# Moving projections, output and transposes next to the products with the values, in two 16-head attention stages

## The chip, the cores and the metric

The kernel runs on one core of a Trainium2 chip. The metric is the device time of one execution in microseconds. A core has TensorE (PE in the rows, its weight loads PEld), VectorE (DVE), ScalarE (ACT), GpSimd (POOL) and the queue SP, which starts the DMA transfers. Every engine works through its own instructions strictly in order and waits on semaphores that the others raise.

## The reference

A chain of eight blocks on a 2048 x 128 input (4 batches of 512 positions), each followed by a residual addition and a layer norm. Two of the eight hold plain multi-head attention with 16 heads of 8 columns, and the change lies in these two alone:

```python
q, k, v = (split_heads(x @ W) for W in (Wq, Wk, Wv))      # 16 heads of 8 columns
scores = einsum('bhqd,bhkd->bhqk', q, k) / sqrt(8)         # 512 x 512 for each head and batch
attn = softmax(scores)
out = einsum('bhqk,bhkd->bhqd', attn, v) @ Wo
```

## The kernel before

Each of the two stages (`headwise_softmax_stage`) takes 16 steps: 4 batches by 4 groups of 4 heads. A step has 16 units: 4 tiles of 128 queries by 4 heads. All engines walk through the same list of positions, `positions`, one unit at a time, and each engine's queue is written out by hand from the same unit number `u`.

For a unit at position p:

- TensorE makes the scores of 128 queries against 512 keys in one of three banks (`scores`, L663). It may do so when the maximum of three positions earlier is done.
- VectorE takes the negated row maximum of the bank (`maximum`, L800) and puts it into a column of the tile `shift`.
- 21 positions later TensorE makes the same scores turned round, keys by queries, with the maximum already subtracted (`scores_by_key`, L673), and ScalarE takes the exponential (L746).
- For every fourth unit (u = 3, 7, 11, 15), three positions behind that, TensorE makes the four heads' products with the values (`values`, L684). These use all 128 rows of the array, where the scores use 32.

How the maximum gets into the turned scores: the 16 maxima of a step are rounded to the format of the products (`rest_of_shift`, L806, a copy into `max_hi`), the difference to the rounded value is put into a second column (L808), TensorE transposes the four tiles of `shift` (L712, kind "shift"), and VectorE adds the result to the queries of the step (L824, `shifted`). The turned scores of a step begin at unit 5 of the next step and wait for that addition.

Four more things happen once a step and share one bank, `w_bank`, one after the other. The list `WORK` says at which unit TensorE makes them and for which step: the projection k and the projection q of the next step (L652), v once for every batch, that is every fourth step (L649), and the output y of three steps earlier (L717). After k or q ScalarE writes a rounded copy (`round_`, L729), and VectorE the rest (`rest`, L794), which frees the bank. ScalarE copies v (L739) and y (L770). GpSimd multiplies the sums of the values with the inverse row sums (L782) and adds the copied output to x (L786). The inverse row sums pass through DRAM: ScalarE's copy of the sums (L764), DMA out and in, VectorE's reciprocal (L832), DMA out and in.

On every engine the unit's own instruction comes first (scores, exponential, maximum), and what is due once a step at that unit stands behind it. On TensorE the values stand ahead of the entry of `WORK`.

Of the kernel before, what the change touches and what calls it, by code (L numbers as in the profile page):

```python
# [9 lines left out]
ALU = mybir.AluOpType  # L10
# [232 lines left out]
GROUPS = 4  # L243
UNITS = 16
# [9 lines left out]
def paired_softmax_stage(nc, m):  # L254
# [34 lines left out]

    WORK = ((0, 1, "k", 1), (1, 0, "v0", 1), (1, 1, "q0", 1), (2, 1, "y", -1), (3, 0, "v1", 1), (3, 1, "q1", 1))  # L290
    PERIODS = GQ_PAIRS // 2

    def work_at(d, place):
        step, at = divmod(d, 4)
        for period, where, what, ahead in WORK:
            n = step + ahead
# [260 lines left out]
HW_STEPS = GROUPS * B  # L557
# [4 lines left out]
def headwise_softmax_stage(nc, m, weights, split_q, y_scale, sums_dram, inverse_dram):  # L562
# [18 lines left out]
    shift = lambda n: part(m.tmp3, n % 2).rearrange("p (t h c) -> p t h c", t=NT, h=4)  # L581
# [5 lines left out]
    max_hi = m.max_hi[:]  # L587
# [5 lines left out]
    split = lambda i: m.split[("k8", split_q)[i]]  # L593


    WORK = ((2, "shift", -1), (5, "k", 1), (8, "q", 1), (10, "v", 1), (13, "y", -3))
    uses = [("k", 0), ("q", 0), ("v", 0)]
    for step in range(HW_STEPS + 4):
        for _, what, ahead in WORK:
            n = step + ahead  # L600
# [2 lines left out]
                    uses.append(("v", n // GROUPS))  # L603
            elif 0 <= n < HW_STEPS:
                uses.append((what, n))
    positions = range((HW_STEPS + 4) * UNITS)

    with stage(nc, "weights_in ones_set shift_zeroed work_ps k_rounded q_rounded k_done q_done v_done shift_added y_done "
                   "s_ready max_done lo_step shift_ready st_ready exp_done pv_done o_done sums_out sums_in "
# [9 lines left out]
        def wait_work(eng, what, n):  # L619
            eng.wait_ge(s["work_ps"], uses.index((what, n)) + 1)  # L620
# [23 lines left out]
        def _(pe):  # L644
# [31 lines left out]
            def values(n, t):  # L676
                if t == 0:
                    pe.wait_ge(s["v_done"], batch(n) + 1)
                    if n:
                        pe.wait_ge(s["o_done"], n)  # L680
                first = UNITS * n + 4 * t
                pe.wait_ge(s["exp_done"], first + 4)
                for h in range(4):
                    last = nc.tensor.matmul(o_bank[rows(h), :], v_of(batch(n))[:, t, 4 * group(n) + h, :], pT(first + h),  # L684
                                            start=t == 0, stop=t == NT - 1)
                last.then_inc(s["pv_done"], 1)
# [4 lines left out]
            for p in positions:  # L691
# [6 lines left out]
                if 0 <= i < HW_SLOTS and i % 4 == 3:  # L698
                    values(i // UNITS, i % UNITS // 4)
                for at, what, ahead in WORK:  # L700
                    n = step + ahead
# [18 lines left out]
        @block.scalar  # L720
        def _(act):
            nc.scalar.preload_act_table_set("natural_log_exp_and_others")

            def round_(i, n):
                what = "kq"[i]
                wait_work(act, what, n)
                if n:
                    act.wait_ge(s[("k_done", "q_done")[i]], n)
                nc.scalar.activation(rounded(i), w_bank, ACT.Identity, scale=split(i)[:, 0:1],  # L729
                                     bias=split(0)[:, 2:3] if i == 0 else 0.0)\  # L730
                    .then_inc(s[("k_rounded", "q_rounded")[i]], 1)

            def copy_values(b):
                wait_work(act, "v", b)
                if b >= 2:
                    act.wait_ge(s["pv_done"], NT * GROUPS * (b - 1))
                else:
                    act.wait_ge(s["ones_set"], 1)
                nc.scalar.copy(v_of(b)[:, :, :, 0:8], w_bank.rearrange("p (t h c) -> p t h c", t=NT, h=16))\  # L739
                    .then_inc(s["v_done"], 1)  # L740

            def exponential(i):
                act.wait_ge(s["st_ready"], i + 1)
                if i >= 8:
                    act.wait_ge(s["pv_done"], (i - 8) // 4 + 1)
                nc.scalar.activation(pT(i), st_bank(i), ACT.Exp).then_inc(s["exp_done"], 1)  # L746

            round_(0, 0)
            round_(1, 0)
            copy_values(0)  # L750
            for p in positions:
                step, u = divmod(p, UNITS)
                if 0 <= p - HW_LAG < HW_SLOTS:
                    exponential(p - HW_LAG)
                if u in (5, 9) and step + 1 < HW_STEPS:
                    round_((5, 9).index(u), step + 1)
                if u == 10 and step + 1 < HW_STEPS and (step + 1) % GROUPS == 0:
                    copy_values((step + 1) // GROUPS)
                n = step - 2
                if u == 8 and 0 <= n < HW_STEPS:  # L760
                    act.wait_ge(s["pv_done"], NT * (n + 1))
                    if n >= 3:
                        act.wait_ge(s["scaled_done"], n - 2)
                    nc.scalar.copy(oT(n), o_bank).then_inc(s["o_done"], 1)  # L764
                n = step - 3
                if u == 14 and 0 <= n < HW_STEPS:
                    wait_work(act, "y", n)
                    if n >= 2:
                        act.wait_ge(s["y_added"], n - 1)
                    nc.scalar.activation(y_sb(n), w_bank, ACT.Identity, scale=y_scale).then_inc(s["y_done"], 1)  # L770
# [17 lines left out]
        @block.vector  # L788
        def _(dve):
            def rest(i, n):  # L790
                dve.wait_ge(s[("k_rounded", "q_rounded")[i]], n + 1)
                if i == 0 and n >= 3:
                    dve.wait_ge(s["st_ready"], UNITS * (n - 2))
                nc.vector.scalar_tensor_tensor((kT, qT)[i](n), w_bank, split(i)[:, 1:2], rounded(i), ALU.mult, ALU.add)\  # L794
                    .then_inc(s[("k_done", "q_done")[i]], 1)

            def maximum(p):
                n, u = divmod(p, UNITS)
                dve.wait_ge(s["s_ready"], p + 1)
                nc.vector.tensor_reduce(shift(n)[:, u // 4, u % 4, 0:1], s_bank(p), AX.X, ALU.max, negate=True)\  # L800
                    .then_inc(s["max_done"], 1)

            def rest_of_shift(n):
                by_unit = lambda c: shift(n)[:, :, :, c]
                dve.wait_ge(s["max_done"], UNITS * (n + 1))
                nc.vector.tensor_copy(max_hi, by_unit(0)).then_inc(s["lo_step"], 1)  # L806
                dve.wait_ge(s["lo_step"], n + 1)
                nc.vector.tensor_tensor(by_unit(1), by_unit(0), max_hi, ALU.subtract).then_inc(s["shift_ready"], 1)  # L808

            rest(0, 0)  # L810
            rest(1, 0)
            dve.wait_ge(s["shift_zeroed"], 2)
            for p in positions:
                step, u = divmod(p, UNITS)
                if u == 0 and 0 <= step - 1 < HW_STEPS:
                    rest_of_shift(step - 1)
                if p < HW_SLOTS:
                    maximum(p)
                n = step - 1
                if u == 3 and 0 <= n < HW_STEPS:  # L820
                    wait_work(dve, "shift", n)
                    if n >= 2:
                        dve.wait_ge(s["st_ready"], UNITS * (n - 1))
                    nc.vector.tensor_tensor(shifted(n), qT(n), w_bank, ALU.add).then_inc(s["shift_added"], 1)  # L824
                if u in (6, 10) and step + 1 < HW_STEPS:
                    rest((6, 10).index(u), step + 1)
                n = step - 3
                if u == 2 and 0 <= n < HW_STEPS:
                    dve.wait_ge(s["sums_in"], 16 * (n + 1))
                    if n >= 2:  # L830
                        dve.wait_ge(s["inverse_out"], 16 * (n - 1))
                    nc.vector.reciprocal(inverse_of(n), sums_of(n)).then_inc(s["inverse_done"], 1)  # L832
# [1009 lines left out]
def build(nc, a, first=1, stages=99):  # L1842
    with ExitStack() as held:
# [76 lines left out]
        if first <= 6 <= stages:  # L1920
            load_columns(nc, [(m.s[:], m.x[:]), (m.cols[:, 0:5], a["l2f_cols"])])
            headwise_softmax_stage(nc, m, a["l2f_attn"], "q2", 1.0, sums_dram, inverse_dram)
            norm_stage(nc, m, m.x, m.h, 1e-6, weight=m.cols[:, 1:2], bias=m.cols[:, 2:3], add=m.cols[:, 0:1], copy=m.x)
            router_stage(nc, m, "double", a["l2f_wr"], scratch)
            experts_stage(nc, m, ExpertShape("gelu"), a["l2f_experts"], 0, scratch)
            norm_stage(nc, m, m.x, m.x, 1e-6, weight=m.cols[:, 3:4], bias=m.cols[:, 4:5])
            norm_stage(nc, m, m.x, m.x, 1e-5, residual=m.s, copy=m.h)
        if first <= 7 <= stages:
            headwise_softmax_stage(nc, m, a["l3a_attn"], "q3", (S / (S - 1.0)) ** 0.5 / D, sums_dram, inverse_dram)
            norm_stage(nc, m, m.x, m.x, 1e-5)  # L1930
# [200 lines left out]
```

## Time and profile before

| | us |
|---|---|
| median of three runs | 4742.36 (4738.89 to 4750.62) |
| the profiled execution | 4756.3 |
| its span | 4754.3 |
| TensorE busy | 3872.9 (81%) |
| VectorE busy | 2878.1 (61%) |
| ScalarE busy | 2276.1 (48%) |
| GpSimd busy | 1706.4 (36%) |

The two stages with 16 heads take from about 3822 to 4128 us and from about 4420 to 4706 us of the span. Busy times of TensorE contain the latency of pipelined products, so a busy TensorE is not one at its limit. The granted clock is the share of TensorE's full 2.4 GHz.

### The profile page before, as it was taken

To read this page: it belongs to the slowest core of one execution; us is meant where nothing else is said; L and a number is where in the kernel's file an instruction comes from. 1 tells how busy PE (TensorE), PEld (TensorE's weight loads), DVE (VectorE), ACT (ScalarE), POOL (GpSimd) and SP (SyncE) were. 2 spreads that over 40 slices of the span, in tenths; PEclk is the share of its full clock that TensorE was granted. 3 is DMA by queue.
4 is the path that set the end of the run, shared out by engine and by line. 5 is a ranking of instruction groups with operands and counts; after the bars stand their busy time and mean duration, and the time that the engine had idled before them with its cause. 6 is when DMAs were issued, how large, how long until landed. Compare 5 with 4: busy or idle time off the path is not lost. (4 is left out here: it accounts for less than half of the span.)

```text
span 4754.3 us, 71622 instructions
## 1 busy us (share of the span) xinstructions
PE 3872.9 (81%) x22038; PEld 2283.4 (48%) x22038; DVE 2878.1 (61%) x5941; ACT 2276.1 (48%) x5164; POOL 1706.4 (36%) x1765
## 2 busy tenths in 40 slices
PE   4899688996889968899686767758869979788796
PEld 2455464555645556455572333332247723266232
DVE  3677576775767757577574555543346567456684
ACT  1555455554555545555453242341134446477464
POOL 0788227882278822788220000001112201122111
PEclk7999898998999989899898989979989979799797
DMA  0111111111111111111112212111100000011000
GB/s 35 47 37 36 41 73 46 36 37 42 73 47 36 36 42 73 45 37 37 42 73 83 69 35 80 65 51 37 37 28 1 1 28 6 14 74 49 17 7 14
DMA packets 85869, 198.03 MB, mean 42 GB/s; under 512 B 28704, under 2 KB 32544, under 8 KB 74656
## 3 DMA queue, kind: packets, MB, share of 16 engines
q1 hardware_dynamic: 85536, 194.02, 12.8%
q8 instruction: 156, 2.56, 0.2%
q14 instruction: 177, 1.45, 0.1%
HBM read 126.45 MB, written 1.97 MB: 27 GB/s over the span
## 5 line engine op out<-in xcount | busy, mean ns | idle before, releaser
L1187 POOL TENSOR_TENSOR x<-x,tmp 128x512 f32<-128x512 f32 x200 | 269.0, 1345 | 1685.3 <-DVE tmp L1176 924.0
L481 POOL TENSOR_TENSOR by_head<-by_head,small 128x128 f32<-128x128 f32 (+3 forms) x1024 | 781.0, 795 | 208.8 <-DVE small L510 208.8
L438 ACT ACTIVATE by_head<-psum,small 128x128 f32<-128x128 f32 (+3 forms) x1024 | 536.3, 535 | 633.9 <-DVE small L506 633.9
L1028 PE MATMUL psum<-h_parts,w_parts 128*128 128x512 f32 x2016 | 521.7, 400 | 80.1 <-DVE w_parts L1120 80.1
L506 DVE TENSOR_REDUCE small<-psum 128x1 f32<-128x128 f32 (+3 forms) x1024 | 430.6, 483 | 204.0 <-PE psum L363 203.0
L1028 PEld LDWEIGHTS psum<-h_parts,w_parts 128*128 128x128 f32 x2016 | 391.0, 194 | 167.2 <-DVE w_parts L1120 83.2
L373 PE MATMUL psum<-const,by_head 128*128 128x128 f32 x2560 | 382.7, 276 | 97.8 <-ACT gates L445 66.9
L373 PEld LDWEIGHTS psum<-const,by_head 128*128 128x128 f32 x2560 | 278.4, 141 | 285.0 <-issue 241.6
L1104 ACT ACTIVATE tmp<-psum 128x512 f32<-128x512 f32 x320 | 191.6, 599 | 455.5 <-PE psum L1028 232.2
L1028 PE MATMUL psum<-parts,w_parts 128*128 128x512 f32 x1248 | 350.2, 400 | 56.3 <-DVE parts L1125 54.5
L1156 DVE TENSOR_TENSOR tmp<-tmp,psum 128x512 f32<-128x512 f32 x320 | 219.3, 685 | 277.2 <-ACT tmp L1104 269.2
L800 DVE TENSOR_REDUCE tmp<-psum 128x1 f32<-128x512 f32 x512 | 326.2, 682 | 96.7 <-PE psum L663 96.7
L1125 DVE TENSOR_TENSOR parts<-tmp,parts 128x512 fp32r<-128x512 f32 x416 | 324.1, 787 | 73.4 <-ACT parts L1084 72.4
L746 ACT ACTIVATE by_head<-psum 128x512 f32<-128x512 f32 x512 | 284.3, 601 | 158.9 <-PE psum L673 157.1
L358 PE MATMUL psum<-big,p 64*128 64x128 f32 (+3 forms) x2048 | 350.7, 461 | 3.5 <-ACT by_head L438 2.9
L470 POOL TENSOR_TENSOR tmp<-tmp,positions 128x512 f32<-128x512 f32 x192 | 245.1, 1276 | 208.1 <-DMA tmp<-tmp 207.8
L1028 PEld LDWEIGHTS psum<-parts,w_parts 128*128 128x128 f32 x1248 | 228.5, 189 | 132.7 <-DVE parts L1125 86.3
L1084 ACT CAST parts<-tmp 128x512 fp32r<-128x512 f32 x416 | 256.2, 616 | 22.3 <-DVE tmp L1156 19.3
L501 DVE TENSOR_TENSOR tmp<-tmp,positions 128x512 f32<-128x512 f32 x192 | 202.9, 1057 | 88.1 <-ACT tmp L432 88.1
L344 PE MATMUL psum<-h,w 128*128 128x512 f32 x384 | 210.5, 631 | 39.4 <-ACT gates L426 17.8
L510 DVE RECIPROCAL small<-small 128x1 f32<-128x1 f32 x1024 | 138.7, 156 | 158.6 <-ACT by_head L438 158.2
L673 PE MATMUL psum<-h_parts,parts 32*128 32x512 f32 x512 | 205.3, 504 | 18.9 <-DVE h_parts L824 14.7
(244 smaller groups left out, 6992.6 us busy)
## 6 DMA issues: line engine op xcount, KB each, us to landing
gates<-gates_by_expert SPq DMA_DIRECT2D x53, 1024.0 KB, 5.5
tmp<-tmp SPq DMA_DIRECT2D x768, 64.0 KB, 2.0
gates<-l1a_decays_dram SPq DMA_DIRECT2D x20, 1024.0 KB, 4.9
w<-l0f_experts_dram SPq DMA_DIRECT2D x36, 384.0 KB, 3.0
w<-l1a_attn_dram SPq DMA_DIRECT2D x22, 384.0 KB, 3.3
w<-l0f_attn_dram SPq DMA_DIRECT2D x4, 1408.0 KB, 6.2
hb<-h SPq DMA_DIRECT2D x22, 256.0 KB, 3.6
h<-x SPq DMA_DIRECT2D x20, 256.0 KB, 2.3
```

The costliest lines, as they stand in the source:

```text
L358: nc.tensor.matmul(s_bank(2 * p + c), qT(n, stack(p))[rows(c), tile(p) * P:(tile(p) + 1) * P], kT(n)[rows(c), 0:width(p)], start=True, sto ...
L373: last = nc.tensor.transpose(t_bank(u)[:, t * P:(t + 1) * P], probs(u)[:, t * P:(t + 1) * P], m.ident[:])
L438: nc.scalar.activation(probs(u), s_bank(u), ACT.Exp, bias=neg_max(u), accum_out=row_sum(u))\
L470: nc.gpsimd.tensor_tensor(turned(i), turned(i), table(1 if i == 0 else 3), ALU.mult)\
L481: nc.gpsimd.tensor_tensor(probs(u), probs(u), row_inv(u).to_broadcast([P, width(u // 2)]), ALU.mult)\
L506: nc.vector.tensor_reduce(neg_max(u), s_bank(u), AX.X, ALU.max, negate=True).then_inc(s["max_done"], 1)
L746: nc.scalar.activation(pT(i), st_bank(i), ACT.Exp).then_inc(s["exp_done"], 1)
L800: nc.vector.tensor_reduce(shift(n)[:, u // 4, u % 4, 0:1], s_bank(p), AX.X, ALU.max, negate=True)\
L1028: ins = nc.tensor.matmul(bank, w_part(a, slot, name, f), values(b), start=first and i == 0, stop=last and i == 2)
L1084: nc.scalar.copy(hidden_part(0, k), hidden(k)).then_inc(s["hidden_rounded"], 1)
L1125: nc.vector.tensor_tensor(hidden_part(1, k), hidden(k), hidden_part(0, k), ALU.subtract)\
L1187: nc.gpsimd.tensor_tensor(acc, acc, part(c), ALU.add).then_inc(s["acc_done"], 1)
```

## The change

The entries of `WORK` move to the units in which TensorE also makes the products with the values, directly behind them: transposes of the maxima from unit 2 to 3, k from 5 to 7, q from 8 to 11, y from 13 to 15; v goes from 10 to 13. What ScalarE and VectorE do with the results moves along, y's copy into unit 0 of the following step, and the list of positions gets one more. The copy that rounds the maxima becomes a multiplication by 1.0 with the same operands.

```diff
-    WORK = ((2, "shift", -1), (5, "k", 1), (8, "q", 1), (10, "v", 1), (13, "y", -3))
+    WORK = ((3, "shift", -1), (7, "k", 1), (11, "q", 1), (13, "v", 1), (15, "y", -3))
-    positions = range((HW_STEPS + 4) * UNITS)
+    positions = range((HW_STEPS + 4) * UNITS + 1)
 # ScalarE
-                if u in (5, 9) and step + 1 < HW_STEPS:
-                    round_((5, 9).index(u), step + 1)
-                if u == 10 and step + 1 < HW_STEPS and (step + 1) % GROUPS == 0:
+                if u in (8, 12) and step + 1 < HW_STEPS:
+                    round_((8, 12).index(u), step + 1)
+                if u == 14 and step + 1 < HW_STEPS and (step + 1) % GROUPS == 0:
                     copy_values((step + 1) // GROUPS)
-                n = step - 3
-                if u == 14 and 0 <= n < HW_STEPS:
+                n = step - 4
+                if u == 0 and 0 <= n < HW_STEPS:
                     wait_work(act, "y", n)
 # VectorE
-                nc.vector.tensor_copy(max_hi, by_unit(0)).then_inc(s["lo_step"], 1)
+                nc.vector.tensor_scalar(max_hi, by_unit(0), 1.0, None, ALU.mult).then_inc(s["lo_step"], 1)
-                if u == 3 and 0 <= n < HW_STEPS:
+                if u == 4 and 0 <= n < HW_STEPS:
                     wait_work(dve, "shift", n)
-                if u in (6, 10) and step + 1 < HW_STEPS:
-                    rest((6, 10).index(u), step + 1)
+                if u in (8, 12) and step + 1 < HW_STEPS:
+                    rest((8, 12).index(u), step + 1)
```

## Rows read from the trace of the kernel before

**Rows 1.** The page's forty slices: granted clock of TensorE in tenths.
```profile
PEclk7999898998999989899898989979989979799797
```

**Rows 2.** Windows: stretch, busy us (instructions) of each engine, clock, DMA, GB/s.
```profile
3833.60:4088.48 254.88, 228.83 (x1124) 79.68 (x1124) 206.30 (x344) 161.04 (x295) 31.95 (x26) 0.88 0.03 6
```

**Rows 3.** Timeline of VectorE and GpSimd: start, length, what. First stage.
```profile
3865.35 0.18 DVE L806 CAST max_hi<-tmp 128x16 fp32r<-128x16 f32 x1
3878.95 0.18 DVE L806 CAST max_hi<-tmp 128x16 fp32r<-128x16 f32 x1
...
3914.23 1.27 POOL L786 TENSOR_TENSOR x<-x,tmp 128x512 f32<-128x512 f32 x1 [5.57 <-ACT tmp L770]
3914.36 1.18 DVE L806 CAST max_hi<-tmp 128x16 fp32r<-128x16 f32 x1
3929.13 1.18 DVE L806 CAST max_hi<-tmp 128x16 fp32r<-128x16 f32 x1
3943.90 1.18 DVE L806 CAST max_hi<-tmp 128x16 fp32r<-128x16 f32 x1
3961.74 1.18 DVE L806 CAST max_hi<-tmp 128x16 fp32r<-128x16 f32 x1
...
4006.03 1.18 DVE L806 CAST max_hi<-tmp 128x16 fp32r<-128x16 f32 x1
4026.44 1.18 DVE L806 CAST max_hi<-tmp 128x16 fp32r<-128x16 f32 x1
```

**Rows 4.** Groups of one step (3915.67 to 3930.44); then 13 roundings' min/median/max in ns.
```profile
L800 DVE TENSOR_REDUCE tmp<-psum 128x1 f32<-128x512 f32 x17 | 10.9, 681 | 1.5 <-PE psum L663 1.5
L794 DVE SCALAR_TENSOR_TENSOR parts<-psum,const,h_parts 128x512 fp32r<-128x512 f32 x2 | 1.5, 746 | 0.0
...
L806 DVE CAST max_hi<-tmp x13: 1172/1177/1184, 3899.6 to 4088.5; 128x16 fp32r<-128x16 f32 x13
```

**Rows 5.** Timeline of all engines in one undisturbed step, units 2 to 6.
```profile
3915.67 1.88 DVE L800 TENSOR_REDUCE tmp<-psum 128x1 f32<-128x512 f32 x3
3915.91 0.63 PE L712 MATMUL psum<-const,tmp 128*128 128x128 f32 x4 [0.71 <-DVE tmp L808]
3916.46 0.50 PE L663 MATMUL psum<-parts 32*128 32x512 f32 x1
...
3916.89 1.06 PE L684 MATMUL psum<-by_head,gates 128*32 128x512 f32 x8
...
3917.89 0.50 PE L663 MATMUL psum<-parts 32*128 32x512 f32 x1
...
3918.16 0.68 DVE L824 TENSOR_TENSOR h_parts<-parts,psum 128x512 fp32r<-128x512 f32 x1
...
3919.31 1.12 PE L652 MATMUL psum<-x,w 128*128 128x512 f32 x2
3919.42 0.60 ACT L746 ACTIVATE by_head<-psum 128x512 f32<-128x512 f32 x1 [0.37 <-PE psum L673]
...
3920.37 0.49 PE L663 MATMUL psum<-parts 32*128 32x512 f32 x1
...
3920.48 0.78 ACT L729 ACTIVATE h_parts<-psum,const 128x512 fp32r<-128x512 f32 x1 [0.46 <-PE psum L652]
...
3920.90 0.69 DVE L800 TENSOR_REDUCE tmp<-psum 128x1 f32<-128x512 f32 x1 [0.86 <-PE psum L663]
```

**Rows 6.** Timeline: two products in a row; v's wait. Windows: clock after it, and at the end.
```profile
314.92 1.88 PE L342 MATMUL psum<-tmp,w 128*128 128x512 f32 x4
316.64 0.82 PE L373 MATMUL psum<-const,by_head 128*128 128x128 f32 x6
...
3955.66 1.16 PE L649 MATMUL psum<-w,x 128*128 128x128 f32 x8 [1.85 <-DVE parts L794]
...
4018.00:4020.00 2.00, 2.00 (x14) 1.11 (x17) 0.59 (x1) 1.02 (x2) 0.00 (x0) 0.85 0.04 4
...
4671.00:4672.00 1.00, 1.00 (x11) 0.03 (x3) 0.06 (x1) 0.40 (x1) 0.00 (x0) 0.68 0.02 1
```

## The prediction

> **What bounds the kernel now.** I read the page's forty slices first: the two 16-head stages are the 33rd to 35th and the 38th to 40th slice, and in them the granted clock is not always full [rows 1]. Then the table of windows: in the 254.88 us from the first maximum of the first stage to its last rounding, TensorE is busy 228.83, VectorE 206.30, ScalarE 161.04 and GpSimd 31.95 us [rows 2]. Nobody is saturated by this table, so the answer is in the order of the queues, and I took one step (16 units) apart in the timeline.
>
> The roundings of the maxima mark the steps. An undisturbed step takes 14.77 us (3914.36 to 3929.13) [rows 3]; there are 16 such, eight in each stage, and two more of the kind that a low clock makes longer. The first step at full clock of each stage takes 13.60 (3865.35 to 3878.95). A step in which the values of a new batch are projected takes 17.84 (3943.90 to 3961.74), or 20.41 where the clock falls in it (4006.03 to 4026.44); of six such steps four have the fall.
>
> In an undisturbed step VectorE has 13.3 us of work and 1.5 us of waiting for scores [rows 4]. Two waits make these 1.5: 0.86 us ahead of the seventh maximum [rows 5], and 0.6 ahead of the tenth. Both have one form. The projection of k (or q) takes TensorE 1.06 us (3919.31 to 3920.37), the next scores stand behind it, and a maximum can start 0.53 us after its scores do (3920.37, 3920.90). TensorE may be only three scores ahead of the maxima (three banks), that is some 1.9 us of VectorE's time (three maxima, 1.88 us in the rows). So VectorE bounds the step, with TensorE's blocks showing through where they are longer than what the three banks hold.
>
> Of VectorE's 13.3 us one is no work: the rounding of 16 numbers takes 1.18 us where GpSimd's addition of the output started 0.13 us ahead of it (3914.23) and runs until 3915.50, but 0.18 us in the steps before GpSimd has outputs to add [rows 3]. It ends 0.04 us behind that addition. The 13 roundings from 3899.6 on in the first stage all take 1172 to 1184 ns [rows 4]; the second stage has the same 13, so 26 are held up.
>
> **The change part by part.** *Rounding.* The output's product goes from unit 13 to 15, its copy from unit 14 to unit 0 of the next step. By the order of the queues the copy then stands behind the exponential of unit 0, whose scores TensorE issues only after values and output, so GpSimd's addition starts about 0.9 us after the first maximum of the step, 1.2 us behind the rounding. The rounding takes 0.18 again: 1.00 less in each of the 26. The multiplication by 1.0 I price like the copy, 0.18, the row of the same 16 numbers unhindered. Here a rule speaks against half of the change. The Trainium skill, "SBUF — State Buffer", section "Who interferes with whom", says that casts and operations with a scalar alike can use the port pair that VectorE shares with GpSimd, and that whoever starts second waits for the whole instruction. The rows of the rounding agree for the cast; by the rule the product would wait the same 1.18 if the addition still started ahead of it, and then all of the 1.00 comes from moving the output. My sum is the same by both, as the addition moves away.
>
> *The waits of a step, worked out.* Time 0 is the start of the first maximum, a maximum is 0.63. Links from rows [rows 5]: a unit's two score products 0.43 ahead of a full-array product (3916.46 to 3916.89), 0.65 for two or more units; values 1.00 (3916.89 to 3917.89); projection 1.06; transposes 0.6; a product to its reader 0.53; exponential 0.55 to 0.60; ScalarE's rounding 0.68 to 0.78; VectorE's rest 0.75; addition of the shift 0.68. Where two full-array products stand together a product costs 0.86 (two pairs from 314.92 to 316.64 [rows 6]), so values and projection together are 1.72 to 2.06; I take 1.86, as one change of tile shape of about 0.2 is saved.
> - Unit 3: scores need maximum 0 (0.63), values start 1.11, transposes behind them, scores of unit 4 at 2.55 (before, the transposes lay at unit 2 under maxima 0 to 2). Maximum 3 ends at 2.68, maximum 4 starts at 3.08: a new wait of 0.40. The addition of the shift now follows maximum 4 and ends at 4.38.
> - Unit 5's product by key waits for it: 4.43. TensorE has had nothing to do since 2.97, 1.4 us. Values of unit 7 start at 5.08, k behind them, scores of unit 8 at 6.94. Maximum 7 ends at 6.20, maximum 8 starts at 7.47: a wait of 1.27.
> - k's rounding now stands on ScalarE behind the exponential of unit 8, whose scores stand behind k: 6.94 + 0.56 + 0.57, then 0.68, so VectorE's rest starts at 8.8 and maximum 8 has ended at 8.16: a wait of 0.6.
> - Values of unit 11 at 8.64, q at 9.57, scores of unit 12 at 10.5. Maxima 9 to 12 end at 11.95, all covered. q's rounding ends at 12.33: a wait of 0.4.
> - Values and output of unit 15 end at 14.3, under maxima 13 to 15, which end at 14.87; with rounding and subtraction (0.3) the next step starts at 15.2.
>
> As a sum: 14.77 − 1.00 (rounding) − 1.45 (old waits) + 2.67 (new waits) + 0.2 (a maximum that starts late costs 0.69, three times) = 15.2, or +0.4 a step. With blocks of 1.72 it is 14.9, of 2.06 it is 15.6. TensorE needs about 1.5 to 2 us less per step (four changes of tile shape of some 0.2, and scores of several units in one run), which is worth nothing while it waits for VectorE. The same links in the old order give 14.77.
>
> The counts: 18 steps of the undisturbed kind by +0.4 = +7.2. The two steps that had no stall to lose go from 13.60 to 15.0: +2.8. A step with values of a new batch: v still waits for the rest of q (rest ends 13.1, TensorE empty from 11.1), but one more maximum lies under it; I get 17.5 for 17.84: 6 by −0.3 = −1.8. The last step of each stage has no k and q and keeps the 1.00: −1.8. Start and tail even: the two steps at half clock gain from a later k about what the later shift costs, and in the tail the last output waits for DMA, not for its unit; I allow 2 us each way. Sum: +6 us.
>
> *The clock.* TensorE is granted 1.2 or 2.4 GHz. Before v it has nothing to do for 1.85 us (3955.66 [rows 6]); in four of these six places the clock falls just after (0.85 from 4018 to 4020, then half), and it stays low for some 10 us or more. At the stage's end, with only small products and 0.7 us empty, it falls too (0.68 at 4671). In the undisturbed steps, whose emptiest place is 0.4 to 0.5 us, it never falls. The new order has 1.4 us empty in 22 more steps, between these two. A fall costs 20.41 less 17.84, about 2.6 us. None of 22 is nothing, two in three is +38; between the two I take one in three: +19. The Trainium skill, "TensorE: Matmul & The Clock Gate", section "What's actually happening", says that half rate is the default and activity releases it; the rows of the v steps agree.
>
> The profiled execution is 4756.3 us (span 4754.3), 13.9 above the median of 4742.4, perhaps by its own falls. I set the difference on the median: 4742.4 + 6 + 19 = 4768 rounded up.
>
> **The rivals.**
> 1. *The clock holds.* Then only the +6 is left: 4748, with 4738 to 4758 by the blocks' two ends. For it: 1.4 is less than 1.85, and two of six of those did not fall. Chance 0.29.
> 2. *Faster: the maxima are not kept waiting.* The stall of 1.00 goes and the new waits are no longer than the old 1.45 (three scores ahead plus the rest and the addition cover the blocks): 26 steps by −1.0 gives 4716. It decides below 2.45 us of new waits in a step, and I count 2.67, so links shorter by 0.3 bring it to zero. Against it: each link is a measured one, and the 0.86 us wait of now shows that a block of 1.06 alone already shows through. Chance 0.21.
> 3. *The stall stays.* GpSimd's addition, or its product of sums, still starts ahead of the rounding, and the product waits as the cast did: 26 by 1.0 on top of the +6, 4774. Against it: 1.2 us of distance. Chance 0.07.
> 4. *My forecast:* longer steps and falls in a part of them, 4768, its own range 4757 to 4800. Chance 0.43.
>
> **The numbers.** About 0.3% (14 us) is what this kernel's measurement can tell from no change, 4728 to 4757. Slower: forecast 0.43, rival 3, and a small part of rival 1: 0.52. Within: most of rival 1 and a little of rival 2: 0.27. Faster: 0.21. The range takes in rival 2's lower side without its tail and the falls in two of three steps: 4716 to 4800.
>
> **What would show it.** The product of 16 numbers at 0.18 in every step, GpSimd's addition starting after it; VectorE's waits for scores at 2 us or more a step instead of 1.5, the longest ahead of maximum 8; a wait of VectorE's rest for ScalarE's rounding, which now shows hardly ever; steps of 15.2; TensorE empty for 1.4 us ahead of unit 5's product by key; the granted clock under 1.00 in steps without v. Wrong it is if steps come out under 14.5, which would mean that values and projection together take far less than 1.8 us or that a later link of the chain is hidden.

## The result and the profile after

The changed kernel takes 4831.05 us (4829.71 to 4835.03, four runs), the one before 4745.68 on the same chip (4738.89 to 4750.62, four runs): a ratio of 1.0182 [1.0165, 1.0200]. It is slower, as forecast, but by 85 us and not by 25, and it lies outside the range that ended at 4800. The profiled span is 4830.3 us, 76.0 longer than before.

The page first: TensorE's busy share and granted clock in the forty slices after the change, and the group of the maxima, first before, then after (busy us, mean ns, then idle us ahead of them and who ended it).

```profile
PE   4899688997899968999777767768699777597876
...
PEclk7999899998999989999889989989899789697897
...
L800 DVE TENSOR_REDUCE tmp<-psum 128x1 f32<-128x512 f32 x512 | 326.2, 682 | 96.7 <-PE psum L663 96.7
L800 DVE TENSOR_REDUCE tmp<-psum 128x1 f32<-128x512 f32 x512 | 329.5, 682 | 152.7 <-PE psum L663 152.3
```

A maximum costs what it did before, 682 ns; VectorE's waits ahead of them went from 96.7 to 152.7 us. So TensorE brings the scores later.

The rounding of the maxima, all 32 in one row (shortest, median and longest in ns):

```profile
L806 DVE TENSOR_SCALAR max_hi<-tmp x32: 174/175/178, 3845.2 to 4739.5; 128x16 fp32r<-128x16 f32 x32
```

The stall of 1.00 us is gone in all of the 26 steps that had it [rows 3, 4]. Nevertheless a step of full clock is longer, 16.45 us (3939.87 to 3956.32) for 14.77. Its groups on VectorE, to be read against those of before [rows 4]:

```profile
L800 DVE TENSOR_REDUCE tmp<-psum 128x1 f32<-128x512 f32 x16 | 10.3, 682 | 2.7 <-PE psum L663 2.7
L794 DVE SCALAR_TENSOR_TENSOR parts<-psum,const,h_parts 128x512 fp32r<-128x512 f32 x2 | 1.5, 751 | 1.2 <-ACT h_parts L729 1.2
```

Waits of 3.9 us stand where 1.5 stood. The timeline of the same step shows where; its first maximum starts at 3940.17:

```profile
3940.17 1.88 DVE L800 TENSOR_REDUCE tmp<-psum 128x1 f32<-128x512 f32 x3
...
3941.00 1.28 POOL L786 TENSOR_TENSOR x<-x,tmp 128x512 f32<-128x512 f32 x1 [9.84 <-ACT tmp L770]
...
3943.45 0.69 DVE L800 TENSOR_REDUCE tmp<-psum 128x1 f32<-128x512 f32 x1 [0.69 <-PE psum L663]
...
3944.06 0.68 DVE L824 TENSOR_TENSOR h_parts<-parts,psum 128x512 fp32r<-128x512 f32 x1
...
3944.79 0.49 PE L673 MATMUL psum<-h_parts,parts 32*128 32x512 f32 x1 [1.36 <-DVE h_parts L824]
...
3945.45 1.06 PE L684 MATMUL psum<-by_head,gates 128*32 128x512 f32 x8
...
3946.45 1.13 PE L652 MATMUL psum<-x,w 128*128 128x512 f32 x2
...
3947.51 0.49 PE L673 MATMUL psum<-h_parts,parts 32*128 32x512 f32 x1
...
3948.04 0.69 DVE L800 TENSOR_REDUCE tmp<-psum 128x1 f32<-128x512 f32 x1 [1.40 <-PE psum L663]
...
3948.56 0.77 ACT L729 ACTIVATE h_parts<-psum,const 128x512 fp32r<-128x512 f32 x1
...
3949.22 0.59 ACT L764 COPY tmp<-psum 128x512 f32<-128x512 f32 x1
3949.37 0.75 DVE L794 SCALAR_TENSOR_TENSOR parts<-psum,const,h_parts 128x512 fp32r<-128x512 f32 x1 [0.64 <-ACT h_parts L729]
...
3949.91 1.07 PE L684 MATMUL psum<-by_head,gates 128*32 128x512 f32 x8 [0.63 <-issue]
...
3950.91 1.13 PE L652 MATMUL psum<-x,w 128*128 128x512 f32 x2
...
3952.50 0.69 DVE L800 TENSOR_REDUCE tmp<-psum 128x1 f32<-128x512 f32 x1 [0.58 <-PE psum L663]
...
3953.74 0.75 DVE L794 SCALAR_TENSOR_TENSOR parts<-psum,const,h_parts 128x512 fp32r<-128x512 f32 x1 [0.55 <-ACT h_parts L729]
```

Three things are to be seen. VectorE waits ahead of the maxima 4 and 8, the rest of k, maximum 12 and the rest of q: 0.69, 1.40, 0.64, 0.58 and 0.55 us. Four of these places were forecast; the one ahead of maximum 12 was not, as the working had maxima 9 to 12 covered. Values and projection together take 1.00 and 1.06 (3945.45, 3946.45, 3947.51), with nothing saved. And the values of unit 11 start 0.10 us after the end of ScalarE's copy of the sums (3949.22 and 0.59), although TensorE had nothing else to do for 0.63: the tag says "issue", yet these are the first values of a step, and their bank is free only after that copy.

Then the windows, step by step (busy us and instructions of TensorE, its weight loads, VectorE, ScalarE, GpSimd; granted clock; DMA share; GB/s). The third row is a step with v. The last row is the stretch of twelve steps from the fourth rounding of the stage to its sixteenth.

```profile
3863.93:3882.80 18.87, 14.67 (x72) 4.68 (x72) 12.40 (x21) 10.34 (x21) 0.00 (x0) 0.82 0.01 1
3923.41:3939.87 16.46, 12.85 (x75) 4.08 (x74) 12.50 (x23) 10.59 (x21) 2.55 (x2) 1.00 0.02 5
3956.32:3976.81 20.49, 15.57 (x77) 5.83 (x76) 12.59 (x23) 10.86 (x21) 2.55 (x2) 0.81 0.02 5
3997.60:4015.62 18.02, 14.43 (x75) 4.33 (x74) 12.50 (x22) 10.58 (x21) 2.55 (x2) 0.91 0.03 6
...
3904.26:4118.25 213.99, 169.15 (x900) 53.66 (x900) 149.00 (x262) 127.30 (x241) 30.59 (x24) 0.91 0.03 6
```

In steps without v the clock is now at 0.91 or 0.82 again and again; before, 16 of the 18 undisturbed steps had it in full or nearly so. Inside the step that starts at 3997.60, behind the place where TensorE is empty for 1.36 us (it ends at 4002.52), windows of 2 us show one fall:

```profile
4002.00:4004.00 2.00, 1.48 (x9) 0.50 (x13) 1.98 (x4) 0.95 (x2) 0.00 (x0) 0.76 0.14 33
4004.00:4006.00 2.00, 2.00 (x9) 0.50 (x2) 0.37 (x1) 0.63 (x2) 1.27 (x1) 0.50 0.00 0
4006.00:4008.00 2.00, 1.55 (x8) 0.30 (x6) 0.65 (x1) 0.62 (x2) 0.00 (x0) 0.88 0.00 0
4008.00:4010.00 2.00, 1.28 (x10) 0.37 (x10) 1.36 (x4) 2.00 (x5) 0.00 (x0) 1.00 0.00 1
```

The clock is at half for between 3 and 4 us and full again, and the step takes 18.02 us for 16.45. From the fourth rounding of each stage on, such a fall begins within 2 us of the end of the 1.36 us in 12 of 24 steps.

### The profile page after: what moved, and what is told of

It is laid out like the page before. It is cut to its first block and busy times, and to the rows that moved or that the text cites. A ratio compares the mean times of both kernels' runs of the same rounds, so it can differ in the third digit from the quotient of the medians.

```text
span 4830.3 us, 71622 instructions
## 1 busy us (share of the span) xinstructions
PE 3881.6 (80%) x22038; PEld 2273.6 (47%) x22038; DVE 2857.1 (59%) x5941; ACT 2265.0 (47%) x5164; POOL 1705.1 (35%) x1765
## 5 line engine op out<-in xcount | busy, mean ns | idle before, releaser
L800 DVE TENSOR_REDUCE tmp<-psum 128x1 f32<-128x512 f32 x512 | 329.5, 682 | 152.7 <-PE psum L663 152.3
L1084 ACT CAST parts<-tmp 128x512 fp32r<-128x512 f32 x416 | 256.3, 616 | 23.3 <-DVE tmp L1156 20.2
L673 PE MATMUL psum<-h_parts,parts 32*128 32x512 f32 x512 | 185.7, 515 | 46.7 <-DVE h_parts L824 41.1
```

The source lines that it names most:

```text
L1084: nc.scalar.copy(hidden_part(0, k), hidden(k)).then_inc(s["hidden_rounded"], 1)
```

## The experiments

Ratios are against the kernel before on the same chip, with 95% intervals. The runs lie on several chips, where the kernel before has medians of 4742 to 4751 us, so differences between two runs are good to a few us only; the ratios are the safer measure. "Held" below means GpSimd's addition made to wait.

**1. The product alone.** Before, with

```diff
-nc.vector.tensor_copy(max_hi, by_unit(0))...
+nc.vector.tensor_scalar(max_hi, by_unit(0), 1.0, None, ALU.mult)...
```

> The kernel before with one edit: the copy that rounds the maxima is the multiplication by 1.0. Theory port (the second engine to start waits for the other's whole instruction, cast and product alike): GpSimd's addition still starts 0.13 us ahead, the product takes 1.18 us in the 26 steps with an output, ratio 1.000 (within 0.1%). Rival (the cast is slow by itself beside GpSimd, a product is not): 0.18 in all 32, and 26 x 1.0 = 26 us less, ratio 0.9945.

4740.57 for 4741.94 us, 1.0003 [0.9987, 1.0018]. Two neighbouring steps in VectorE's timeline:

```profile
3888.91 1.18 DVE L806 TENSOR_SCALAR max_hi<-tmp 128x16 fp32r<-128x16 f32 x1
...
3903.68 1.18 DVE L806 TENSOR_SCALAR max_hi<-tmp 128x16 fp32r<-128x16 f32 x1
```

The product is held up for as long as the cast was, and a step stays at 14.77. The Trainium skill, "SBUF — State Buffer", section "Who interferes with whom", says that both casts and operations with a scalar can take the port pair that VectorE shares with GpSimd; the trace agrees, 1.18 us for both.

**2. The addition held.** Before, GpSimd's addition waiting for the maxima's second column:

```diff
+pool.wait_ge(s["shift_ready"], min(n + 4, HW_STEPS))
 nc.gpsimd.tensor_tensor(x(batch(n)), x(batch(n)), y_sb(n), ALU.add)...
```

> The kernel before with one edit: GpSimd's addition of an output waits until VectorE's subtraction behind the rounding of that step is done; cast kept, all units where they were. Theory port: the cast takes 0.18 in all 32, a step 14.77 - 1.00 = 13.77 us, 26 us less in all, ratio 0.9945. Rival (what VectorE saves in the stall comes back as waits for scores): steps stay near 14.77 and the waits for scores grow by up to 1.0 a step, ratio 1.000. A mixture would show as a step between.

4710.81 us, 0.9932 [0.9912, 0.9952]. VectorE and GpSimd about two step boundaries:

```profile
3926.48 0.18 DVE L807 CAST max_hi<-tmp 128x16 fp32r<-128x16 f32 x1
3926.69 0.18 DVE L809 TENSOR_TENSOR tmp<-tmp,max_hi 128x16 f32<-128x16 f32 x1
3927.04 1.27 POOL L787 TENSOR_TENSOR x<-x,tmp 128x512 f32<-128x512 f32 x1 [6.58 <-DVE tmp L809]
...
3940.28 0.18 DVE L807 CAST max_hi<-tmp 128x16 fp32r<-128x16 f32 x1
```

A step is 13.80. The stall was all on the path, and one wait on an engine that is off the path removes it without moving a product of TensorE.

**3. After, with the copy back.** The changed kernel with the cast in place of the product.

> The changed kernel with the product put back to the copy (cast). Theory: with the output's addition starting after the rounding, the cast takes 0.18 in all 32 as the product does; time equal to the changed kernel, 4831 within 0.2%. Rival (the product is what ended the stall there): 1.18 in 26 steps, and the steps longer by up to 1.0.

4834.04 us, 1.0197 [1.0167, 1.0226]: the same as the changed kernel. All 32 casts are short:

```profile
L806 DVE CAST max_hi<-tmp x32: 174/175/178, 3835.8 to 4737.3; 128x16 fp32r<-128x16 f32 x32
```

With run 1 this settles the rounding: the operation is worth nothing in either order.

**4. Output alone.** Before, with y at unit 15 and its copy at unit 0 of the next step:

```diff
-WORK = (..., (13, "y", -3))
+WORK = (..., (15, "y", -3))
-positions = range((HW_STEPS + 4) * UNITS)
+positions = range((HW_STEPS + 4) * UNITS + 1)
-n = step - 3
-if u == 14 and 0 <= n < HW_STEPS:
+n = step - 4
+if u == 0 and 0 <= n < HW_STEPS:
```

> The kernel before with only the output moved: y at unit 15, its copy at unit 0 of the next step. Theory chain: the rounding's stall goes (0.18 in all 32), but scores 0 stand behind values and y, 1.1 us later than VectorE could use them, and the transposes of unit 2 wait for the copy of y (one bank), another 0.5: a step of 15.4, that is +0.6 where the held addition gave -1.0. Rival (only the stall counts): 13.8, as with the addition held.

4819.75 us, 1.0134 [1.0104, 1.0163]. The rounding is short in all 32 steps here too. The windows of three steps after each other, and TensorE's row ahead of the transposes in the first:

```profile
3882.89:3897.93 15.04, 13.59 (x74) 4.18 (x72) 12.51 (x22) 10.90 (x20) 2.55 (x2) 0.96 0.04 8
3897.93:3914.62 16.69, 15.23 (x78) 4.69 (x74) 12.51 (x23) 10.89 (x20) 2.56 (x2) 0.91 0.03 5
3914.62:3931.23 16.61, 15.13 (x79) 5.19 (x76) 12.51 (x23) 10.90 (x20) 2.55 (x2) 0.92 0.04 6
```

```profile
3885.30 0.66 PE L712 MATMUL psum<-const,tmp 128*128 128x128 f32 x4 [0.96 <-ACT tmp L770]
```

The transposes share `w_bank` with the output, so they wait for the copy of y, and TensorE is empty for 0.96 us (0.71 before [rows 5]). The shortest of the undisturbed kind are 15.02, 0.25 over the old 14.77 although 1.00 was saved, and most are 16.6 or longer at a clock under 0.93; eight steps of 22 to 27 us pass wholly at half clock (0.50, the first at 3965.20). So the part of the change that removes the stall costs 71 us by itself, nearly all of it by the clock: 0.25 in some 20 steps would be 5 (an estimate).

**5. The transposes alone.** Before, "shift" at unit 3, its addition at unit 4.

```diff
-WORK = ((2, "shift", -1), ...)
+WORK = ((3, "shift", -1), ...)
-if u == 3 and 0 <= n < HW_STEPS:
+if u == 4 and 0 <= n < HW_STEPS:
```

> The kernel before with one move: the transposes at unit 3 behind the values, the addition of the shift at VectorE's unit 4; copy, k, q, v and y as before. Theory chain (a block behind unit 3's values delays scores 4, the addition follows maximum 4, k follows the product by key that waits for the addition): the addition ends at 4.55 us of the step instead of 3.17, everything behind it 1.36 later, a step of 16.1 us with the stall of the cast kept; about +30 us from the chain, 4770 to 4790 with falls of the clock. Rival (fewer changes of tile shape pay, the rest is slack): 14.77 or less.

4926.92 us, 1.0373 [1.0354, 1.0393]: the slowest of all, by a change of one unit. Steps of 20.4 to 21.8 us, 27 with v. A window in the second stage:

```profile
4600.00:4700.00 100.00, 90.57 (x322) 27.47 (x314) 56.17 (x91) 45.94 (x84) 10.13 (x8) 0.60 0.02 4
```

The mean clock is 0.60 here; from the third rounding of each stage to the last no step is above 0.75. The expected 16.1 was right for a chain at full clock, as the next run shows, but 4770 to 4790 was missed by 137 us and more.

**6. The same with TensorE kept busy.** One extra 128x512 product per step, of weights, into the bank of the next scores, ahead of unit 5's product by key:

```diff
 if u == 0:
+    q = i + HW_LAG + 1
+    if q < HW_SLOTS:
+        pe.wait_ge(s["max_done"], q - 2)
+        nc.tensor.matmul(s_bank(q), w_of(0, 0), flat[:, 0:CH], start=True, stop=True)
     pe.wait_ge(s["shift_added"], n + 1)
```

> The kernel before with the transposes alone moved to unit 3 (as in the run of that name, 4927 us, steps of 20.4 to 21.8 at a granted clock of 0.60 to 0.65), and one more product of 128x512 per step while TensorE waits for the addition of the shift; its result is used nowhere. Theory clock (the move costs the chain 1.4 us a step, and the other five come from the clock that falls in that empty stretch in every step): steps of 16.2 to 16.5 at clock 1.00 in most places, some 100 us less, 4800 to 4830. Rival (the steps are long by their chain, not by the clock): 20 us and more, 4927.

4858.51 us, 1.0227 [1.0204, 1.0250]: 68 us less than run 5 for a product whose result nobody reads. Steps of 16.16 now appear:

```profile
4658.97 1.18 DVE L810 CAST max_hi<-tmp 128x16 fp32r<-128x16 f32 x1
...
4675.13 1.18 DVE L810 CAST max_hi<-tmp 128x16 fp32r<-128x16 f32 x1
```

But other steps are still 17.6 to 24 us, and I had expected 4800 to 4830. Another empty place is left: the scores that wait for the first maximum behind the held-up rounding leave TensorE empty for 1.21 us (it ends at 4661.02 in this step, without a fall). In other steps, also without v, the clock falls just behind it, as at 4018.20 and 4574.56, and the steps take 20.45 and 20.44. One filled place doesn't keep the clock up.

**7. k, q and v alone.** Before, with k at 7, q at 11, v and its copy at 13; ScalarE's roundings and VectorE's rests at 8 and 12.

```diff
-WORK = (..., (5, "k", 1), (8, "q", 1), (10, "v", 1), ...)
+WORK = (..., (7, "k", 1), (11, "q", 1), (13, "v", 1), ...)
```

> The kernel before with k, q and v at units 7, 11 and 13 and what reads them at 8, 12 (v's copy at 13), transposes at 2 and y at 13 as before. Theory chain: k's rounding stands behind the exponential of unit 8 and ScalarE's copy of the sums behind that, the values of unit 11 wait for the copy, and y at 13 now waits for the rest of q: a step of some 17 us, the longest of the three single moves. Rival (waits move but do not add): 15 us.

4864.95 us, 1.0258 [1.0230, 1.0286]. A step at full clock is 17.58, 2.81 over 14.77, where I expected about 17:

```profile
3945.41:3962.99 17.58, 13.44 (x81) 4.29 (x78) 13.41 (x23) 10.81 (x21) 2.56 (x3) 1.00 0.04 6
```

The three parts alone cost 71, 179 and 117 us, together 367, and the whole change 85. The chains don't add up either: at full clock a step is longer by 0.25, 1.39 and 2.81 us, together 4.45, and with the whole change by 1.68, so each part's waits are partly covered by the others'. How the rest of the difference, which is the clock's, comes about is not shown.

**8. The changed kernel with the extra product.** The edit of run 6 on the changed kernel.

> The changed kernel with one product of 128x512 more per step (weights by weights, into the bank that the scores of unit 6 overwrite; its result is used nowhere) in the 1.36 us in which TensorE waits for the addition of the shift. Theory clock (this empty stretch lets the clock fall in five of nine steps without v): clean steps stay 16.45, those of 18.0 to 20.8 vanish in large part, about 25 us less than the changed kernel, 4806. Rival (the steps of 18.0 to 20.8 are not from this stretch, but from v's wait or the waits behind unit 8): the same steps stay long, 4831 or a little more where the product is in the way.

4783.36 us, 1.0084 [1.0064, 1.0104]: 47.7 us less than the changed kernel, 46 by the two ratios. Windows of twelve steps of the stage, of a plain step, of a step with v and of the one behind it; then TensorE's timeline at the extra product:

```profile
3889.79:4091.81 202.02, 169.85 (x929) 55.42 (x926) 148.94 (x263) 127.17 (x241) 30.61 (x24) 0.99 0.03 6
3908.93:3925.37 16.44, 13.88 (x77) 4.38 (x76) 12.50 (x23) 10.57 (x21) 2.56 (x2) 1.00 0.03 5
4011.37:4028.97 17.60, 13.74 (x80) 5.02 (x80) 12.59 (x22) 10.86 (x21) 2.55 (x2) 1.00 0.03 6
4028.97:4046.56 17.59, 15.01 (x82) 4.63 (x82) 12.60 (x23) 10.89 (x22) 2.55 (x2) 1.00 0.03 6
```

```profile
3928.85 1.12 PE L673 MATMUL psum<-w 128*128 128x512 f32 x2
...
3930.29 0.50 PE L677 MATMUL psum<-h_parts,parts 32*128 32x512 f32 x1 [0.32 <-DVE h_parts L828]
```

A plain step is as long as without the product, 16.44, so it costs nothing; what it does is to leave 0.32 us empty instead of 1.36, and the clock is 0.99 where it was 0.91. In the 24 steps from the fourth roundings on, no fall follows this place any more; those that are left in the middle of the stages begin at v's 1.85 us, in four of its six places. This run splits the loss: the chain stays, most of the clock's part goes. I had expected 4806 and so still had the clock too small. It also shows a step with v at full clock: 17.60, and 17.59 for the one behind it, where there were 17.84 and 14.77.

**9. The copy of the sums first.** The changed kernel, with ScalarE's copy of the sums (L764) moved ahead of the exponential of unit 8:

```diff
+    n = step - 2
+    if u == 8 and 0 <= n < HW_STEPS:
+        ...
+        nc.scalar.copy(oT(n), o_bank).then_inc(s["o_done"], 1)
     if 0 <= p - HW_LAG < HW_SLOTS:
         exponential(p - HW_LAG)
```

> The changed kernel with one edit: ScalarE copies the sums of the values ahead of the exponential of unit 8 instead of behind exponential and rounding of k. Theory (the values of unit 11 wait for that copy, 3949.81 to 3949.91 in the trace of the changed kernel; the chain of the step runs through it): values of unit 11 start when their own scores are through, some 0.6 to 0.7 us earlier, steps of 15.8 instead of 16.45, 26 steps by 0.65 = 17 us less than the changed kernel, about 4814. Rival (the block of TensorE and ScalarE's late rounding bound the step, the copy doesn't): steps stay 16.45, 4831.

4825.80 us, 1.0171 [1.0150, 1.0191]: no difference from the changed kernel that the intervals show, where 4814 was expected. Two of its steps:

```profile
3994.03:4011.32 17.29, 14.78 (x75) 4.64 (x74) 12.40 (x22) 10.65 (x20) 2.54 (x2) 0.90 0.03 6
...
4609.31:4625.06 15.75, 13.22 (x75) 4.23 (x74) 12.40 (x22) 10.59 (x21) 2.56 (x2) 1.00 0.04 7
```

At full clock the step is 15.75, 0.70 shorter, as expected: the copy was a link of the chain. But of the twelve plain steps (no v in them nor in the step before, from the fifth rounding on) only two are at full clock, where the changed kernel has eight; most are near 17.3 at 0.90, with the fall behind the same 1.36 us, and the gain was lost there. Why a fall follows this place more often here is not shown.

**10. Both on the changed kernel.** The edits of runs 8 and 9.

> The changed kernel with both edits of before: the copy of the sums ahead of the exponential of unit 8, and the extra product that holds TensorE busy while it waits for the shift. Theory (two separate costs, the chain's missed link of 0.65 to 0.7 us a step and the clock): clean steps 15.75, and as the clock now falls less often the shorter chain shows in the time: 17 us less than with the extra product alone, about 4766. Rival (the shorter chain brings falls of the clock in other steps, as it did without the extra product): 4783 or more.

4788.33 us, 1.0082 [1.0053, 1.0111]: a miss, no better than run 8. Plain steps are 15.75 to 15.78, but the steps with v and those behind them are about 18.1 and 18.7, at clocks of 0.88 and 0.93: at v's 1.85 us the clock falls in all four of these steps, where in run 8 it fell in two of the same four. From the first projection to the last addition the two stages take 640.8 us against 633.7 in run 8, each in the one profiled execution. So the shorter chain does shorten the plain steps, and the clock takes the gain back around v.

**11. A better order.** Run 2's kernel with v one unit later, at 11:

```diff
-WORK = (..., (10, "v", 1), ...)
+WORK = (..., (11, "v", 1), ...)
-if u == 10 and step + 1 < HW_STEPS and (step + 1) % GROUPS == 0:
+if u == 11 and step + 1 < HW_STEPS and (step + 1) % GROUPS == 0:
```

> The kernel before with the addition held until the subtraction is done, and v at unit 11 behind the values (its copy at ScalarE's unit 11), nothing else moved. Theory: the values of unit 11 fill TensorE's wait for the rest of q (0.9 instead of 1.85 us empty), one more maximum lies under v: steps with v of 16.2 instead of 16.85 and fewer falls of the clock in them; 4 to 12 us less than with the addition held alone, 4698 to 4707. Rival (v in unit 11 delays the scores of unit 12 by as much as it saves): 4711.

4683.26 us, 0.9874 [0.9852, 0.9895], 65 us under the kernel before it ran beside (4748.34) and more than I expected. The window of thirteen steps, v's row and the step with v:

```profile
3866.60:4049.10 182.50, 175.41 (x984) 62.17 (x980) 158.43 (x285) 141.40 (x261) 31.88 (x25) 1.00 0.04 8
```

```profile
3923.43 0.18 DVE L807 CAST max_hi<-tmp 128x16 fp32r<-128x16 f32 x1
...
3934.19 1.16 PE L649 MATMUL psum<-w,x 128*128 128x128 f32 x8 [0.85 <-DVE parts L795]
...
3938.94 0.17 DVE L807 CAST max_hi<-tmp 128x16 fp32r<-128x16 f32 x1
```

With v after the scores of unit 11, TensorE is empty for 0.85 us instead of 1.85 [rows 6], the step with v takes 15.51 instead of 16.85 in run 2, and the clock is full over the whole window. In none of the six steps with v does it fall now, where it fell in four before.

**12. And k and q later.** Run 11 with k at 6 and q at 9, their rests at 7 and 10.

> The best version so far (addition held, v at unit 11) with k one unit later (TensorE and ScalarE at 6, VectorE's rest at 7) and q at 9 (TensorE and ScalarE). Theory chain: scores 6 and scores 9 stand ahead of the projections instead of behind them, so one more maximum covers each block, VectorE's two waits of 0.86 and 0.6 us shrink to some 0.5 and 0.3, steps of 13.2 instead of 13.8, about 15 us less, 4668. Rival (k's rest, later by a unit, delays q and the wait moves there): 13.8 or more, 4683.

4681.90 us, 0.9866 [0.9844, 0.9889], for 4668 expected. Steps of 13.41 for 13.80 and 14.87 for 15.51, yet the whole is the same within the intervals as run 11. About half of what the steps gain goes at once: the second step of each stage takes 16.21 and 16.67 us at clocks of 0.77 and 0.75, where run 11 has 13.60 at full clock.

## Why the prediction was right in its direction and wrong in its size

**The stall: right.** The rounding is 0.17 to 0.18 in all 32 steps, moving the output is what does it, and the product does nothing (runs 1, 3, 4). Rival 3 is excluded.

**The waits of a step: mostly right places, too short.** The new waits are 3.86 us (0.69, 1.40, 0.64, 0.58, 0.55) for 2.67 forecast, and the step is 16.45 for 15.2. Half of the missing 1.19 is the 0.58 ahead of maximum 12, where none was forecast. Up to unit 8 the working was close: values of unit 3 at 1.17 (1.11 forecast), scores of unit 4 at 2.75 (2.55), the shift's addition ended at 4.57 (4.38), scores of unit 8 at 7.34 (6.94). Two terms failed.
- "Values and projection together are 1.72 to 2.06; I take 1.86." It is 2.06: a product of 128 by 32 next to one of 128 by 128 saves nothing. This and the transposes are 0.4 by unit 8. My own upper end of 15.6 allowed for it.
- "Values of unit 11 at 8.64." They started at 9.74. Of these 1.10, 0.40 were there at unit 8, and 0.70 is a link that the chain had left out: they are the first values of a step and need ScalarE's copy of the sums, which stands behind the exponential of unit 8 and now behind k's rounding. Before, k's rounding was done three units earlier. Run 9 prices it at 0.70 too. With that link undone the step is 15.75, near the end of 15.6.

**Steps with v: wrong.** "I get 17.5 for 17.84" holds for that step alone (17.60). The lateness goes on into the next one, 17.59 for 14.77, which I had counted among the plain ones: in run 8 its first maximum waits 1.03 us (it starts at 4030.40), since its scores stand behind the values and the output of unit 15 (4027.78, 4028.81), which v has made late. Besides, in the first such step of each stage the rounding wasn't held up before (0.18 at 3878.95 [rows 3]), so 17.84 there would have been 16.84 at full clock.

**The sum of the chain.** At full clock, by runs 8 and after: 12 plain steps by 1.68 = 20.2 (forecast 4.8); six pairs of a step with v and the one behind it, 35.19 for 32.61, in two of them for 31.61, = 17.5 (forecast 0.6); the two that had 13.60, by 2.7 = 5.4 (an estimate, as they never ran at full clock: 16.45 less the 0.17 by which 14.77 less the stall of 1.00 is over 13.60; forecast 2.8); the two last steps 12.37 for 12.87, = −1.0 (forecast −1.8). Together +42, against +6. Nearly half of the miss is the step behind the one with v; the link that was left out is 8.4 in the plain steps alone.

**The clock: the right mechanism, the places and the price wrong.** It does fall in steps without v once 1.36 us stand empty, as forecast. The two stages, from their first projection to their last addition, went from 601.0 to 679.6 us, +78.5; less the +42 of the chain, some 36 are the clock's and the start's and end's, against 19.
- From the first step with v of each stage to the last rounding it is about 20, near the forecast, but by luck. A fall followed in half of the places and not in a third; it cost 1.6 us in a plain step (18.02 for 16.45) and not 2.6. The 2.6 was itself read from one step: in the kernel before, the steps behind such a fall were long too (19.65 and 15.15 for 14.77). Where three falls come close together, as from 3956.32 on, three steps are long (20.49, 20.79 and 18.02 for 17.60, 17.59 and 16.45). And around the third v of each stage the changed kernel lost less to the clock than the one before.
- The second step of each stage, 13.60 at full clock before, takes 18.87 and 22.01 us at 0.82 and 0.55: 8 us over the 16.3 of the chain.
- What lies ahead of the second rounding and behind the last one is 9 us longer, where the prediction allowed 2 either way.

The bracket of the clock was also misread: "whose emptiest place is 0.4 to 0.5 us", but the row of L712 [rows 5] has 0.71 us in every undisturbed step.

Run 8 takes back 46 of these 78.5 by keeping TensorE busy alone, 17 of them behind the last roundings.

So the failed step is the hand-worked chain (+6 for +42): it left out the link from k's rounding over the copy of the sums to the values of unit 11, took the blocks of values and projection too short, and counted the step behind v as a plain one. Beside it the clock was sized at 19 for 36, with the start and the end of a stage put at nothing. The profiled executions differ by 76.0 us, which the two stages account for; the medians differ by 85 because the profiled execution of the kernel before lay 10.6 above the median of its four runs and the one after 1.3. Rival 2 would have needed waits under 2.45; rival 1 needed the clock to hold, and even then it would have been 42 us and not 6. The direction was forecast for the right reasons, longer waits and falls of the clock; it was given a chance of 0.52.

## What to carry to other kernels

When a step is moved, list for each engine everything that now stands behind it in its queue, and walk each of those to the one who waits for it: the link that the working missed here was a copy that was itself not moved. Walk on into the next step too, since lateness doesn't end with the step that makes it. Where one engine's clock depends on its being kept busy, look at an order's empty places and not only at its chain: a shorter chain with the empty place kept gained nothing (run 9), and one more product in that place gained 48 us (run 8). The length of the longest empty place alone doesn't tell the loss: the same 1.36 to 1.37 us went with a mean clock of 0.91 in the changed kernel and of 0.60 in run 5. A short operation that is held up by another engine's long one can be cured by a wait on the other engine: that gained 31 us (run 2), where moving the output for it lost 71 (run 4).

## What the runs showed of the hardware

The clock was far more sensitive than I had taken it to be. In the old order, with 0.71 us empty ahead of the transposes, no fall began in a plain step; in run 4, with 0.96 us there and the output two units later, steps ran at 0.91 to 0.96 or, eight of them, wholly at half; in the changed kernel, with 1.36 us in every step, a fall, mostly of 3 to 4 us, followed in half of the places; in run 5, with 1.37 us, the mean was 0.60 over a hundred microseconds although TensorE was called busy for 90.57 of them. There a busy TensorE is a slow one, since its products take longer: the values 1.94 us at half clock (4687.22) for 1.06. What decides whether a given empty place is followed by a fall, no run here shows: v's 1.85 us were followed by one in four of six places before the change. The Trainium skill, "TensorE: Matmul & The Clock Gate", section "What's actually happening", has half rate as the default that activity lifts; the recovery in run 8, where only activity was added, agrees: 0.91 to 0.99.
